# Nine small transfers move from ScalarE's queue to GpSimd's, and ScalarE begins with a copy of one zero

## The chip, the cores and the metric

The kernel runs on one core of a Trainium2 chip. A core has TensorE (matrix products, called PE in the profile), VectorE (DVE), ScalarE (ACT), GpSimd (POOL) and SyncE (SP, which here only issues DMAs), each with its own instruction stream, tied together by semaphores. DMAs are issued by an engine and carried out by the core's 16 DMA engines. The metric is the device time of one execution, in microseconds (us). "Landing" is the moment at which a transfer's semaphore is complete.

## What is computed

The reference is an attention layer with a paged key and value cache, added to its input, and a small product per sequence chosen by an index. 32 sequences of 32 tokens with 512 features, 32 query heads and 8 key heads of 128:

```python
q = einsum('bsd,ed->bse', x, Wq); k = ...Wk; v = ...Wv
q = rope(rmsnorm(q, q_norm_w), pos); k = rope(rmsnorm(k, k_norm_w), pos)   # pos = cache_seqlens[:, None] + arange(seqlen)
k_all = concatenate([k_cache[block_table], k]); v_all likewise             # 512 cached keys and 32 new ones
probs = softmax(where(valid, einsum(q, k_all) * SCALE, -1e30))
x = x + einsum(einsum(probs, v_all), Wo)
x = x + einsum('bct,bcd->bdt', x, weights[condition])
```

## The kernel before

Three stages follow one another: `project` (q, k and v of all tokens, to about 300 us of the profile), `attend` (to about 912 us) and `finish` (the output product). The change lies in `project`, in the first things that ScalarE and GpSimd do.

`project` works in units of one tile of 128 tokens (8 tiles) by one chunk of 512 output columns (12 chunks): 96 units. The first chunk is half of v, then come two chunks of k, then q, then the rest of v. fp32 products are made of three products of split numbers: each operand is cast to a high part (ScalarE), and VectorE subtracts to get the low part. A unit has 12 matrix products, four slices of the features by three (L403 to L405). The order of each engine's work is written out by hand, unit by unit, in a function `step` for each engine, with semaphore waits between them.

The start is special. SyncE issues the first weights and the first half of x in four pieces each, in turn (L308, L309), then the second half of x in four (L311), then 1 MB of weights of the next chunk (L313) and small things for the attention stage (L316 to L319). TensorE multiplies zeros as a warm-up (L377), then makes the first four units together, one quarter of the features at a time (L381), as the quarters come in: ScalarE casts weights (L436) and x (L438), VectorE subtracts (L541, L543). Then ScalarE casts the second half of x (L441) and VectorE subtracts it (L546).

Only then VectorE waits for `small_in`, on which the eight small transfers of ScalarE's queue count: four pieces of the positions `pos_i`, `slot_of_p`, `inv`, and the two norm weights in `wb`. From them it computes the angles (L548 to L561), later the tables for the rotation (L579 to L582, which end with the semaphore `tab` at 2). In between it splits the next chunk's weights (L595). GpSimd has nothing to do until then: it sets a constant (L493), copies row numbers (L184), waits for `tab` at 2, issues the first four gathers of cached values (L178), and starts on its share of the k and q units: the power -1/2 for the rms norm, `rs` (L501), and half of the rotation (L510). ScalarE's part of a k or q unit is the squares (L451) and the scaling by `rs` out of the PSUM bank (L459), after which the bank is free (`qp_read`). TensorE may start a unit when the bank of three units before has been read (L398), so the fifth unit of the first k chunk waits for L459 of that chunk's first one. The ninth small transfer is the identity matrix `ident`, which TensorE needs for its transposes (L418).

Of the kernel before, what the change touches and what calls it, by code (L numbers as in the profile page):

```python
# [13 lines left out]
P = 128  # L14
B, S, HID = 32, 32, 512
# [8 lines left out]
TILES = TOK // P  # L24
BT = P // S
# [70 lines left out]
class Scope:  # L96
# [3 lines left out]
    def sb(self, name, shape, dt=F32):  # L100
        return self.ctx.enter_context(self.nc.sbuf_tensor(name, shape, dt))
# [4 lines left out]
    def sem(self, name):  # L106
        return self.ctx.enter_context(self.nc.semaphore(name))
# [96 lines left out]
def project(nc, sh, xT, w_all, seq_tile, seq, inv_freq, sidx, q_w, k_w, pages, page_of_chunk, kT, v_c, iota, ident_d, kq_f, v_f):  # L204

    s = Scope(nc)
    sb, sem = s.sb, s.sem
    with s.ctx:
# [10 lines left out]
        ident = sh.ident  # L219
# [5 lines left out]
        pos_i = sb("pos_i", [P, TILES], I32)  # L225
        pos_f = sb("pos_f", [P, TILES])
        inv = sb("inv", [P, D // 2])
        wb = sb("wb", [P, 2, D])
# [13 lines left out]
        ss = sb("ss", [P, 2, 4])  # L242
        ms = sb("ms", [P, 2, 4])
        rs = sb("rs", [P, 2, 4])
        minus_half = sb("minus_half", [P, 4])

        v_out = [sh.q_raw.rearrange("p a (b n) -> p (a b) n", n=NC_), sh.wo_raw[:, 0, :, :]]
        warm = sh.v_raw[:, 1, VCH - 1, 0:NC_]
# [6 lines left out]
        small_in, ident_in, page_cast = sem("small_in"), sem("ident_in"), sem("page_cast")  # L255
# [12 lines left out]
        const_set, table_step, warm_set, wb_set = sem("const_set"), sem("table_step"), sem("warm_set"), sem("wb_set")  # L268
# [153 lines left out]

        @block.scalar
        def _(act):
            for bl in range(BT):
                src = seq_tile[bl * TILES:(bl + 1) * TILES].partition_broadcast(S)
                act.dma_start(pos_i[bl * S:(bl + 1) * S, :], src).then_inc(small_in, 16)
            act.dma_start(sh.slot_of_p[:, :], sidx).then_inc(small_in, 16)
            act.dma_start(inv[:, :], inv_freq.partition_broadcast(P)).then_inc(small_in, 16)
            act.dma_start(wb[:, 0, :], q_w.partition_broadcast(P)).then_inc(small_in, 16)  # L430
            act.dma_start(wb[:, 1, :], k_w.partition_broadcast(P)).then_inc(small_in, 16)
            act.dma_start(ident[:, :], ident_d).then_inc(ident_in, 16)

            for k in range(KC):
                act.wait_ge(w0_in[k], 16)
                nc.scalar.copy(w_hi[0][:, k, :], w_raw[:, 0, k, :]).then_inc(w0_hi_done, 1)  # L436
                act.wait_ge(x_in[k], 16)
                nc.scalar.copy(x_hi[:, k, halves[0]], x_raw[:, k, halves[0]]).then_inc(x_hi_done, 1)  # L438
# [51 lines left out]

        @block.gpsimd
        def _(pool):
            nc.gpsimd.memset(minus_half[:, :], -0.5).then_inc(const_set, 1)  # L493
            pool.wait_ge(const_set, 1)

# [551 lines left out]
def program(nc, xT, x_tok, w_all, woT, seq, seq_tile, pages, page_of_chunk, cond, q_w, k_w, kT, v_c, mix, inv_freq, sidx, iota, eye, out):  # L1047

    kq_f = nc.dram_tensor("kq_fresh", [B, D, HK * S + HK * P], F32).ap()
    v_f = nc.dram_tensor("v_fresh_all", [B, S, HK * D], F32).ap()  # L1050
    o_f = nc.dram_tensor("heads_out", [B, D, (HK - KEPT) * P], F32).ap()
    sh = Shared(nc)
    with sh.ctx:
        project(nc, sh, xT, w_all, seq_tile, seq, inv_freq, sidx, q_w, k_w, pages, page_of_chunk, kT, v_c, iota, eye, kq_f, v_f.rearrange("b s c -> (b s) c"))
        late = Late(nc)
        with late.ctx:
            attend(nc, sh, late, kT, v_c, kq_f, v_f, o_f, woT)
            finish(nc, sh, late, x_tok, woT, cond, mix, o_f, out)
# [41 lines left out]
```

## Time and profile before

| | us |
|---|---|
| median of three runs | 1100.66 (1099.54 to 1100.8) |
| the profiled execution | 1098.93 |
| its span | 1096.9 |
| TensorE busy in it | 1081.5 (99%) |
| VectorE busy | 837.3 (76%) |
| ScalarE busy | 757.8 (69%) |
| GpSimd busy | 630.8 (58%) |

The span runs from the first to the last instruction; what lies around it took 2.03 us in the profiled execution. TensorE is busy nearly all the time, at a granted clock of 1.00, the upper one of its two levels (2.4 GHz), so the interest is in its few idle microseconds: how long it waits, where, and on whom.

### The profile page before, as it was taken

What the parts mean: (1) busy time and instruction counts of PE and PEld (TensorE: products, weight loads), DVE (VectorE), ACT (ScalarE), POOL (GpSimd) and SP (SyncE); (2) the same over time, 40 slices, a digit from 0 to 9 for tenths busy, and PEclk for the clock granted to TensorE, in tenths of its full rate; (3) what the DMA queues carried; (4) which work ended last, traced back from release to release, by engine and by line L of the source; (5) the groups of instructions that cost most, each with busy time, mean ns of one, the idle gap of its engine ahead of it and who ended that gap; (6) DMA issues with size and microseconds to landing.
All of it is one profiled execution on the core that took longest, in us unless ns stands there. A gap on an engine that the chain in (4) does not pass through costs nothing. (4 is left out here: it accounts for less than half of the span.)

```text
span 1096.9 us, 27055 instructions
## 1 busy us (share of the span) xinstructions
PE 1081.5 (99%) x7448; PEld 968.1 (88%) x7448; DVE 837.3 (76%) x1736; ACT 757.8 (69%) x1741; POOL 630.8 (58%) x726
## 2 busy tenths in 40 slices
PE   8999999999989999999999999999999999999998
PEld 6788888888879999999999999999999997888886
DVE  6798888888658888888888888888888875555555
ACT  5477777777569999999898999899998891000000
POOL 0699999999746857576666666665756650000000
PEclk9999999999999999999999999999999999999999
DMA  7467333443568888979798888888888834644612
GB/s 247 158 195 211 124 118 122 129 138 96 164 234 287 293 295 279 310 261 324 258 314 261 305 274 299 268 302 276 299 285 281 299 117 139 188 116 115 171 58 76
DMA packets 198138, 238.20 MB, mean 217 GB/s; under 512 B 18387, under 2 KB 162259, under 8 KB 196692
## 3 DMA queue, kind: packets, MB, share of 16 engines
q1 hardware_dynamic: 177218, 170.27, 48.3%
q0 software_dynamic: 18432, 67.12, 17.7%
q10 hardware_dynamic: 2450, 0.37, 0.2%
q8 instruction: 16, 0.26, 0.1%
q14 instruction: 22, 0.18, 0.0%
HBM read 197.84 MB, written 39.85 MB: 217 GB/s over the span
## 5 line engine op out<-in xcount | busy, mean ns | idle before, releaser
L781 PE MATMUL outT<-pT,v_raw 128*128 128x128 f32 x2048 | 270.6, 275 | 0.3 <-ACT o_out L825 0.3
L912 DVE CUSTOM_DVE_ANT_0 score<-scores,mask 128x544 f32<-128x544 f32 x256 | 184.3, 720 | 89.5 <-PE scores L755 78.9
L781 PEld LDWEIGHTS outT<-pT,v_raw 128*128 128x128 f32 x2048 | 248.8, 192 | 0.7 <-ACT o_out L825 0.5
L899 DVE TENSOR_TENSOR lo_area<-k_raw,hi_area 128x544 fp32r<-128x544 f32 x253 | 230.0, 909 | 11.1 <-POOL hi_area L844 11.1
L810 ACT ACTIVATE prob<-score,low_s 128x544 f32<-128x544 f32 x256 | 192.5, 752 | 40.5 <-DVE low_s L912 39.6
L844 POOL TENSOR_SCALAR hi_area<-k_raw 128x544 fp32r<-128x544 f32 x253 | 191.2, 760 | 33.2 <-PE scores L755 18.9
L832 ACT ACTIVATE prob<-prob,rtotal 128x512 f32<-128x512 f32 x256 | 183.1, 715 | 0.0
L178 POOL DMA_INDIRECT v_raw<-in_v_c,row_now x128 | 161.8, 1264 | 36.6 <-issue 25.1
L800 ACT COPY pT<-probsT 128x512 f32<-128x512 f32 x256 | 147.7, 577 | 11.4 <-PE probsT L762 2.8
L762 PE MATMUL probsT<-ident,prob 128*128 128x128 f32 x1024 | 153.2, 272 | 0.0
L510 POOL TENSOR_TENSOR o_raw<-o_raw,v_raw 128x256 f32<-128x256 f32 x160 | 134.3, 858 | 0.3 <-ACT o_raw L459 0.3
L762 PEld LDWEIGHTS probsT<-ident,prob 128*128 128x128 f32 x1024 | 121.7, 140 | 0.3 <-issue 0.2
L501 POOL TENSOR_TENSOR rs<-ms,minus_half 128x4 f32<-128x4 f32 x80 | 103.2, 1290 | 16.3 <-DVE ms L604 9.5
L459 ACT ACTIVATE o_raw<-QP,rs 128x128 f32<-128x128 f32 x320 | 91.2, 373 | 15.9 <-POOL rs L501 15.6
L753 PE MATMUL scores<-hi_area 128*128 128x272 f32 x256 | 90.0, 352 | 3.9 <-DVE low_s L912 2.3
L753 PE MATMUL scores<-hi_area,q_hi_odd 128*128 128x272 f32 x256 | 87.7, 342 | 2.0 <-DVE low_s L912 0.2
L451 ACT ACTIVATE o_raw<-QP 128x512 f32<-128x512 f32 x80 | 48.4, 605 | 53.6 <-PE QP L405 52.8
L184 POOL COPY row_now<-v_row 128x4 int32 (+1 forms) x32 | 6.2, 193 | 124.7 <-PE outT L788 98.9
L403 PE MATMUL QP<-w_hi_odd,x_hi 128*128 128x512 f32 x192 | 76.9, 400 | 0.8 <-ACT o_raw L459 0.8
L405 PE MATMUL QP<-w_hi_odd,x_lo 128*128 128x512 f32 x192 | 75.2, 392 | 0.0
L602 DVE TENSOR_REDUCE ss<-o_raw 128x4 f32<-128x512 f32 x80 | 54.6, 683 | 26.5 <-ACT o_raw L451 25.3
L404 PE MATMUL QP<-w_lo_odd,x_hi 128*128 128x512 f32 x192 | 74.7, 389 | 0.0
(128 smaller groups left out, 2357.4 us busy)
## 6 DMA issues: line engine op xcount, KB each, us to landing
k_raw<-in_kT SPq DMA_DIRECT2D x512, 128.0 KB
kq_fresh<-o_raw SPq DMA_DIRECT2D x80, 256.0 KB, 2.3
q_raw<-kq_fresh SPq DMA_DIRECT2D x32, 512.0 KB, 5.5
heads_out<-o_out SPq DMA_DIRECT2D x32, 384.0 KB
o_raw<-heads_out SPq DMA_DIRECT2D x6, 2048.0 KB, 9.4
wo_raw<-in_w_all SPq DMA_DIRECT2D x11, 1024.0 KB, 5.3
wo_raw<-in_woT SPq DMA_DIRECT2D x8, 1024.0 KB, 11.5
k_raw<-kq_fresh SPq DMA_DIRECT2D x32, 128.0 KB
```

What stands on the lines that cost most here:

```text
L178: nc.gpsimd.indirect_dma_start(sh.v_raw[:, par, c, :], None, v_c, bass.IndirectOffsetOnAxis(sh.row_now[:, par, c:c + 1], 0), bounds_check= ...
L501: nc.gpsimd.tensor_tensor(rs[:, p2, :], ms[:, p2, :], minus_half[:, :], ALU.pow).then_inc(rs_done, 1)
L510: tt = nc.gpsimd.tensor_tensor(o[:, :, a:a + 64], r[:, :, c:c + 64], rope_s[:, qk, tile:tile + 1, a:a + 64].to_broadcast([P, 4, 64]), ALU. ...
L753: nc.tensor.matmul(out, hi, k_hi[:, p4, ks], start=True, stop=False)
L762: tr = nc.tensor.transpose(TPa[:, c * P:(c + 1) * P], prob[:, quad2(v), head(v), c * P:(c + 1) * P], ident[:, :])
L781: mm = nc.tensor.matmul(out, v_raw[:, par, c, hd], pT[:, w.slot(2), c * P:(c + 1) * P], start=(c == 0), stop=False)
L800: nc.scalar.copy(pT[:, v.slot(2), :], TPa[:, :]).then_inc(pt_evac, 1)
L810: nc.scalar.activation(prob[:, quad2(u), head(u), :], score[:, u.slot(2), :], ACT.Exp, bias=low_s[:, u.slot(NS):u.slot(NS) + 1], scale=-1. ...
L832: nc.scalar.activation(part, part, ACT.Copy, scale=rtotal[:, quad2(x), head(x):head(x) + 1]).then_inc(pn_done, 1)
L844: nc.gpsimd.tensor_scalar(k_hi[:, p4, :].rearrange("p (n c) -> p n c", c=PSIZE), k_raw[:, par, :, h * PSIZE:(h + 1) * PSIZE], 1.0, 1.0, AL ...
L899: nc.vector.tensor_tensor(k_lo[:, p4, :].rearrange("p (n c) -> p n c", c=PSIZE), k_raw[:, par, :, h * PSIZE:(h + 1) * PSIZE], k_hi[:, p4, ...
L912: nc.vector.tensor_tensor_reduce(score[:, v.slot(2), :].rearrange("p (a c) -> p a c", a=2), SP_[:, v.slot(2):v.slot(2) + 2, 0:HALF], mask[ ...
```

## The change

The nine DMA issues are taken from the head of ScalarE's stream and put at the head of GpSimd's, before its memset. ScalarE's first work is now a copy of one column of the zeros that VectorE sets for the warm-up, into a new tile `act_first` that nothing reads; it waits for that memset.

```diff
@@ -242,6 +242,7 @@
         rs = sb("rs", [P, 2, 4])
+        act_first = sb("act_first", [P, 1])
         minus_half = sb("minus_half", [P, 4])
@@ -422,15 +423,9 @@
         @block.scalar
         def _(act):
-            for bl in range(BT):
-                src = seq_tile[bl * TILES:(bl + 1) * TILES].partition_broadcast(S)
-                act.dma_start(pos_i[bl * S:(bl + 1) * S, :], src).then_inc(small_in, 16)
-            act.dma_start(sh.slot_of_p[:, :], sidx).then_inc(small_in, 16)
-            act.dma_start(inv[:, :], inv_freq.partition_broadcast(P)).then_inc(small_in, 16)
-            act.dma_start(wb[:, 0, :], q_w.partition_broadcast(P)).then_inc(small_in, 16)
-            act.dma_start(wb[:, 1, :], k_w.partition_broadcast(P)).then_inc(small_in, 16)
-            act.dma_start(ident[:, :], ident_d).then_inc(ident_in, 16)
-
+
+            act.wait_ge(warm_set, 1)
+            nc.scalar.copy(act_first[:, :], warm[:, 0:1])
             for k in range(KC):
@@ -490,6 +485,14 @@
         @block.gpsimd
         def _(pool):
+            for bl in range(BT):
...
+            pool.dma_start(ident[:, :], ident_d).then_inc(ident_in, 16)
             nc.gpsimd.memset(minus_half[:, :], -0.5).then_inc(const_set, 1)
```

The first instructions of ScalarE, at the start of `project`, in the kernel before (`wo_raw` holds the raw weights, `k_raw` the raw x, `hi_area` the weights' high part; the names are those of shared buffers):

```order
L427 DMA pos_i<-in_seq_tile 32x8 x4
L428 DMA slot_of_p<-in_sidx 128x1
L429 DMA inv<-in_inv_freq 128x64
L430 DMA wb<-in_q_w 128x128
L431 DMA wb<-in_k_w 128x128
L432 DMA ident<-in_eye 128x128
L436 ACT_TABLE_LOAD
L436 CAST hi_area<-wo_raw 128x512 [waits w0_in0]
L438 CAST x_hi<-k_raw 128x512 [waits x_in0]
```

and in the changed one:

```order
L428 ACT_TABLE_LOAD
L428 COPY act_first<-v_raw 128x1 [waits warm_set]
L431 CAST hi_area<-wo_raw 128x512 [waits w0_in0]
L433 CAST x_hi<-k_raw 128x512 [waits x_in0]
L431 CAST hi_area<-wo_raw 128x512 [waits w0_in1]
```

The table load now stands first, ahead of the copy and its wait, and no DMA stands before the casts.

GpSimd at the same place, before:

```order
L493 MEMSET minus_half 128x4
L184 COPY row_now<-v_row 128x4 [waits rows_done,const_set]
L178 DMA v_raw<-in_v_c,row_now 128x1024 [waits tab,row_set]
L178 DMA v_raw<-in_v_c,row_now 128x1024 x3
L501 ISA
L501 TENSOR_TENSOR rs<-ms,minus_half 128x4 [waits qp_read,ms_done] x2
```

and in the changed kernel:

```order
L490 DMA pos_i<-in_seq_tile 32x8 x4
L491 DMA slot_of_p<-in_sidx 128x1
L492 DMA inv<-in_inv_freq 128x64
L493 DMA wb<-in_q_w 128x128
L494 DMA wb<-in_k_w 128x128
L495 DMA ident<-in_eye 128x128
L496 MEMSET minus_half 128x4
L184 COPY row_now<-v_row 128x4 [waits rows_done,const_set]
```

The nine DMAs stand ahead of the memset and wait for nothing. What follows the copy of row numbers on GpSimd is as before, and the streams of the other engines are unchanged.

## Rows read from the trace of the kernel before

**Rows 1.** The page: busy us, share of the span, instructions, of each engine

```profile
PE 1081.5 (99%) x7448; PEld 968.1 (88%) x7448; DVE 837.3 (76%) x1736; ACT 757.8 (69%) x1741; POOL 630.8 (58%) x726
```

**Rows 2.** Waits of TensorE, whole span: us in total, times, longest

```profile
PE QP L381 <- ACT x_hi L438: 1.6, 1, 1.6
...
PE QP L403 <- ACT o_raw L459: 0.8, 1, 0.8
PE TP L418 <- DVE o_raw L618: 0.5, 1, 0.5
```

**Rows 3.** Windows: span, then busy (x instructions) of PE, PEld, DVE, ACT, POOL

```profile
200.00:300.00 100.00, 100.00 (x506) 83.80 (x505) 80.05 (x135) 71.50 (x193) 86.05 (x89) 1.00 0.38 120
```

**Rows 4.** Timeline of the start: start us, us, engine, line, instruction, idle before

```profile
1.45 5.42 PE L377 MATMUL TP<-v_raw 128*128 128x512 f32 x8 [1.45 <-DVE v_raw L538]
...
5.86 1.28 ACT L436 ACT_TABLE_LOAD   x1 [5.86 <-issue]
...
7.68 0.61 ACT L438 CAST x_hi<-k_raw 128x512 fp32r<-128x512 f32 x1
...
8.44 1.15 PE L381 MATMUL QP<-hi_area,x_hi 128*128 128x512 f32 x4 [1.57 <-ACT x_hi L438]
...
16.68 1.07 PE L381 MATMUL QP<-hi_area,x_hi 128*128 128x512 f32 x4
```

**Rows 5.** DMA issues, one by one: size, us to landing (issued 0.73, 1.19, 3.56, 3.57, 7.38)

```profile
wo_raw<-in_w_all SPq DMA_DIRECT2D x1, 256.0 KB, 3.8
...
k_raw<-in_xT SPq DMA_DIRECT2D x1, 256.0 KB, 4.7
...
wo_raw<-in_w_all SPq DMA_DIRECT2D x1, 256.0 KB, 7.6
...
wb<-in_q_w ACTq DMA_DIRECT2D x1, 64.0 KB, 7.5
...
wo_raw<-in_w_all SPq DMA_DIRECT2D x1, 1024.0 KB, 10.9
...
DMA to landing us min/median/max: 8.6/8.8/8.8
```

The last of these rows is that of L311, the four pieces of x's second half.

**Rows 6.** Timeline of 13 to 18 us, ScalarE and VectorE

```profile
14.26 1.96 ACT L441 CAST x_hi<-k_raw 128x512 fp32r<-128x512 f32 x3 [0.16 <-DMA k_raw<-in_xT]
...
14.13 2.81 DVE L546 TENSOR_TENSOR x_lo<-k_raw,x_hi 128x512 fp32r<-128x512 f32 x4 [0.21 <-ACT x_hi L441]
16.86 0.17 DVE L548 CAST pos_f<-pos_i 128x8 f32<-128x8 int32 x1
```

**Rows 7.** Timeline of 33 to 43 us, the first k units

```profile
33.28 0.69 DVE L582 TENSOR_TENSOR v_raw<-k_raw,wb 128x512 f32<-128x512 f32 x1
...
34.97 1.24 POOL L178 DMA_INDIRECT v_raw<-in_v_c,row_now  x1 [7.85 <-DVE v_raw L582]
36.51 1.00 POOL L178 DMA_INDIRECT v_raw<-in_v_c,row_now  x1 [0.30 <-issue]
...
41.34 1.14 ACT L459 ACTIVATE o_raw<-QP,rs 128x128 f32<-128x128 f32 x4 [4.46 <-POOL rs L501]
...
42.54 0.50 PE L403 MATMUL QP<-w_hi_odd,x_hi 128*128 128x512 f32 x1 [0.85 <-ACT o_raw L459]
```

**Rows 8.** DMA queues, 0 to 30 us: ScalarE's queue, packets, MB, share of 16 engines

```profile
q10 hardware_dynamic: 912, 0.23, 3.4%
```

**Rows 9.** Lines L178 (ns min/median/max) and L994 (4 KB transfers on ScalarE's queue)

```profile
L178 POOL DMA_INDIRECT v_raw<-in_v_c,row_now x128: 1003/1127/1654, 35.0 to 886.4; - x128
...
DMA to landing us min/median/max: 1.5/2.4/6.2
```

**Rows 10.** SyncE's queue in 3:5 and 7:9 us; GB/s in 40 slices of 970:975

```profile
q1 hardware_dynamic: 194, 0.36, 77.9%
...
q1 hardware_dynamic: 394, 0.72, 93.3%
...
GB/s 0 0 0 0 0 0 0 0 0 41 111 172 168 225 209 217 172 180 311 332 348 348 340 348 352 340 356 336 332 328 295 291 295 287 295 279 299 287 287 287
```

More of the change, by code:

```diff
@@ L492, in _ @@
         def _(pool):
+            for bl in range(BT):
+                src = seq_tile[bl * TILES:(bl + 1) * TILES].partition_broadcast(S)
+                pool.dma_start(pos_i[bl * S:(bl + 1) * S, :], src).then_inc(small_in, 16)
+            pool.dma_start(sh.slot_of_p[:, :], sidx).then_inc(small_in, 16)
+            pool.dma_start(inv[:, :], inv_freq.partition_broadcast(P)).then_inc(small_in, 16)
+            pool.dma_start(wb[:, 0, :], q_w.partition_broadcast(P)).then_inc(small_in, 16)
+            pool.dma_start(wb[:, 1, :], k_w.partition_broadcast(P)).then_inc(small_in, 16)
+            pool.dma_start(ident[:, :], ident_d).then_inc(ident_in, 16)
             nc.gpsimd.memset(minus_half[:, :], -0.5).then_inc(const_set, 1)
```

## The prediction

> **What bounds the kernel now.** I read the busy times first. TensorE is busy 1081.5 of 1096.9 us [rows 1], so only its idle time can be won, and what counts is which of its waits comes last. Its list of waits [rows 2] has two near the change: 1.6 us before the first real product, until ScalarE has cast x (L438), and 0.8 us in the first K chunk (L403), until ScalarE has read a bank with the rms scale (L459). After them, beside 0.5 us before a transpose (L418), TensorE is busy without a gap, 100.00 of the 100 us from 200 to 300 us, for one [rows 3]. Whatever time TensorE has when it leaves the wait at L403 it carries to the end; a gain made before that wait is kept only if the wait moves too.
>
> The start [rows 4]: ScalarE issues nine DMAs until just before 5.86 us, loads its table for 1.28 us, casts weights and then x until 8.29 us; TensorE, whose warm-up ends at 6.87 us, waits from there to 8.44 us. The data were there sooner: the first weight piece was issued at 0.73 us and took 3.8 us, x was issued at 1.19 us and took 4.7 us [rows 5], so they landed at 4.53 and 5.89 us.
>
> Then who makes L459 wait. VectorE splits x until about 16.9 us, computes angles and tables without a pause worth naming from 16.86 us [rows 6] to 33.28 + 0.69 = 33.97 us; GpSimd, which waits for the tables, issues four gathers from 34.97 us, computes the first powers, and ScalarE scales at 41.34 us, TensorE goes on at 42.54 us [rows 7]. This chain has GpSimd and VectorE in it and no TensorE result that came last: GpSimd idles 7.85 us for VectorE, ScalarE 4.46 us for GpSimd, TensorE 0.85 us for ScalarE.
>
> **Part 1, the table load and the casts.** The load moves from 5.86 us to ScalarE's first moment, 0.73 us, and ends near 2.0 us; the new copy of 128x1 waits for a memset that ends at 1.39 us, and is priced under the shortest scale by L459, 1.14 / 4 = 0.29 us. Both end before 2.4 us, two microseconds before any data land, so they cost nothing. The first cast of x can then run at 5.89 to 6.50 us instead of 7.68 to 8.29. TensorE cannot use all of that, since its warm-up holds it until 6.87 us: it starts up to 8.44 - 6.87 = 1.57 us sooner. Twelve groups of products follow at 0.91 us a group; the last quarter's weights land at 3.56 + 7.6 = 11.2 us [rows 5] and its x 1.4 us later, before that quarter's new start at 16.68 - 1.57 = 15.1 us [rows 4], so the 1.57 us hold through the first four units.
>
> They do not reach the end. TensorE came to L403 at 42.54 - 0.85 = 41.69 us [rows 7]; it would come at 41.69 - 1.57 = 40.12 us and wait there for the same chain until 42.54 us: 2.42 us in place of 0.85. **Gain from this part alone: 0.**
>
> **Part 2, what moves the chain.** Its head on VectorE needs two things. One is the last x transfers: they take 8.8 us each [rows 5], ScalarE's casts of them end at 14.26 + 1.96 = 16.22 us with waits for DMA before, and VectorE's four subtractions run from 14.13 us back to back [rows 6]. A freer ScalarE gives nothing there, as its casts wait for data. The other is small_in, the eight small transfers; before, the last of them (k_w, issued at 4.17 us) was in hand by then.
>
> The traffic of the nine small transfers was 912 packets that took 3.4% of 30 us, 1.02 us on each DMA engine [rows 8], all of it issued before the last x pieces. If all of it stood behind them, x would land 1.02 us sooner; if it all still stood ahead, 0. GpSimd issues them one by one until about 13 us, so only the last two or so (256 of some 900 packets, 28%) fall behind x: 0.28, say 0.3 us. This is nearer the lower end because the first seven are still issued before the last x has landed.
>
> **Part 3, the nine issues on GpSimd.** Until 26.62 us GpSimd has nothing else but a memset of 0.10 us, so its own time is free. No DMA of this plain kind is issued by GpSimd in the trace; the nearest rows are its gathers. One takes 1.00 us and 0.30 us pass before the next, the first takes 1.24 us and starts 34.97 - 33.97 = 1.0 us after its release [rows 7]. So: 0.73 + 1.0 + 1.24 + 7 x 1.31 = 12.1 us is when the eighth is issued. For the landing I take the 4 KB transfers at the end of the kernel, 2.4 us from issue [rows 9], some 2.1 us after the issue ends: 14.2 us. That is 2.7 us ahead of 16.86, so small_in stays hidden. The slowest gather row is 1.65 us [rows 9]; at 1.65 + 0.30 the eighth is issued at 0.73 + 1.0 + 8 x 1.95 = 17.3 us, less the last pause of 0.3, and lands at 19.1 us: 2.3 us late. Bounds of this part: 0 and +2.3 us; I take 0, since the four gathers that ran one after another on an otherwise quiet GpSimd, as here, are the 1.00 us ones. The identity (the ninth) is first needed at 48 us.
>
> **Sum.** 0 - 0.3 + 0 = -0.3 us. The profiled execution took 1098.93 us (span 1096.9 and 2.03 around it): 1098.6 after. The median of the three runs is 1100.66, 1.73 above the profiled one; carried over, **1100.4 us**. Own bounds: 1100.66 - 1.02 = 1099.6 to 1100.66.
>
> **Weighed against the skill.** The landings show in what order small and large transfers got through: the fourth weight piece (SP, issued 3.56) landed after 7.6 us, q_w (ScalarE, issued 3.57) after 7.5 us [rows 5], as if both queues stood in one line. The Trainium skill, "DMA: Bandwidth & Descriptors", Queues, rings and completion order, says that every DMA engine takes turns between the queue rows it has work for, one packet at a time. By that a small transfer of a queue with little in it passes a long one, small_in would stay near 14 us and the sum would be -0.3; one line for all would give the rival below. The trace's two rows speak for one line, but for ScalarE's and SP's queues only.
>
> **Rival 1, slower: small_in is late.** From the point where the last of the eight lands after 16.86 us, each microsecond passes in full to 42.54 us and to the end, because the wait at L403 is already the last. In one line with SP's transfers, k_w issued near 12 us stands behind the 1 MB of weights, issued at 7.38 us and landed 10.9 us later [rows 5], at 18.3 us: 1.4 us late; behind the 256 KB of L319, issued at 11.10 us, 0.7 us more, at the 0.37 MB per us of 7 to 9 us (0.72 MB in 2 us) [rows 10]: 2.1 us late, 1102.8 us. The slow issue of part 3 gives 2.3 us, 1103.0 us; both together more. Against it: 2.7 us of margin, 0.34 us for each of eight issues. The Trainium skill, "SBUF — State Buffer", Who interferes with whom, has a rule of the same sign: while VectorE copies, casts or does a tensor-scalar operation in a two-port mode, GpSimd cannot write DMA descriptors, while a subtraction of two tensors does not shut it out. From 1.4 to 16.86 us VectorE runs only such subtractions, so by that rule this rival does not come from VectorE; no row here shows a plain GpSimd DMA beside them.
>
> **Rival 2, faster: the transfers' slow start goes.** The data queue moved 0.36 MB in 3 to 5 us and 0.72 MB in 7 to 9 us [rows 10], and the turn lies about 1 us after ScalarE's last issue. If two engines issuing at once was the cause, 3 to 7 us would bring about 0.75 MB more, 2 us of transfer; x lands and the chain starts about 2 us sooner, within the 2.42 us that TensorE can use: 1098.2 to 1098.7 us. Against it: after an idle stretch at 971 us, with SP alone issuing, the rate starts at 111 to 225 GB/s too before it reaches 311 [rows 10], though there for only some 1.2 us.
>
> **Rival 3: TensorE's earlier start counts at the end,** 1100.66 - 1.57 = 1099.1 us. It needs a chain that hangs on TensorE; [rows 7] show each link waiting for another engine.
>
> **Rival 4: the change does nothing,** because the load is not placed first or data land no sooner: 1100.7 us. The order of the instructions shows it first.
>
> **How the numbers follow.** Forecast 57%; rival 1 25% (15% of it over 2.2 us, 10% under); rival 2 8% (6% of it over 2.2 us); rival 3 5%; rival 4 5%. About 0.2%, 2.2 us, is what a measurement of this kernel can tell from no change. Faster by more: 6, and 1 for chance, 7%. Slower by more: 15%. Within: 78%. The range, 1098.7 to 1103.2 us, takes in rival 3, the milder end of rival 2 and both prices of rival 1.
>
> **What would show it.** Right: the table load near 0.8 us; the first L381-type product near 6.9 us; its later stop in the first K chunk grown from 0.85 to about 2.1 us; VectorE's angles starting between 15.9 and 16.9 us, gathers near 34.7, TensorE leaving its stop near 42.2 us; GpSimd's DMAs 1.0 us each, the last before 13.5 us. Wrong: angles after 17 us with an idle VectorE before them (rival 1); a data queue near 0.7 MB in 3 to 5 us (rival 2); a TensorE stop that stays at 0.85 us while the end comes sooner (rival 3).

## The result, and the profile after

| us | before | changed |
|---|---|---|
| median, six runs each | 1100.1 (1098.27 to 1101.72) | 1092.39 (1090.86 to 1094.43) |
| span of the profiled execution | 1096.9 | 1089.8 |

The ratio is 0.9932 [0.9916, 0.9947]: faster by 0.7%, where 1100.4 us and a range of 1098.7 to 1103.2 us were predicted. The head of the page, which answers to [rows 1]:

```profile
PE 1074.5 (99%) x7448; PEld 966.3 (89%) x7448; DVE 813.3 (75%) x1736; ACT 761.4 (70%) x1742; POOL 665.3 (61%) x735
```

TensorE's busy time fell by 7.0 us with the same products. Less idle time at the start would not lower it; VectorE's fell by 24 us and GpSimd's rose by 34.5 us, with nine small DMAs moved. So two things have to be read: the start, and a place where VectorE and GpSimd exchange time.

**The start.** The timeline of the changed kernel, 0 to 19 us (columns as in [rows 4]):

```profile
0.72 1.28 ACT L428 ACT_TABLE_LOAD   x1 [0.72 <-PEq L1097]
1.25 2.27 POOL L490 DMA_DIRECT2D pos_i<-in_seq_tile  x4 [0.82 <-POOLq L1097]
...
5.66 0.56 POOL L495 DMA_DIRECT2D ident<-in_eye  x1
5.83 0.62 ACT L433 CAST x_hi<-k_raw 128x512 fp32r<-128x512 f32 x1 [0.79 <-DMA k_raw<-in_xT]
...
6.59 1.16 PE L382 MATMUL QP<-hi_area,x_hi 128*128 128x512 f32 x4
...
13.49 0.62 ACT L431 CAST hi_area<-wo_raw 128x512 fp32r<-128x512 f32 x1 [3.19 <-DMA wo_raw<-in_w_all]
...
15.66 2.79 DVE L549 TENSOR_TENSOR x_lo<-k_raw,x_hi 128x512 fp32r<-128x512 f32 x4
18.37 0.17 DVE L551 CAST pos_f<-pos_i 128x8 f32<-128x8 int32 x1
```

The table load is first, x is cast at 5.83 us, and TensorE's first real product starts at 6.59 us in place of 8.44 us. GpSimd's last issue ends at 6.22 us, each taking 0.56 to 0.60 us, and VectorE's angles begin right behind its own subtraction, without a wait for `small_in`. But that subtraction begins at 15.66 us, before at 14.13 us [rows 6]. The last pieces of x came later, and the whole chain behind them with it. Nor was it x alone: the fourth piece of the first weights, cast at 11.16 us before, is cast at 13.49 us, after a wait of 3.19 us. The timeline of 30 to 44 us, the same kernel:

```profile
30.71 0.50 PE L404 MATMUL QP<-w_hi_odd,x_hi 128*128 128x512 f32 x1 [1.03 <-DVE w_lo_odd L598]
...
36.44 1.11 POOL L178 DMA_INDIRECT v_raw<-in_v_c,row_now  x1 [7.80 <-DVE v_raw L585]
...
43.91 0.50 PE L404 MATMUL QP<-w_hi_odd,x_hi 128*128 128x512 f32 x1 [2.00 <-ACT o_raw L454]
```

TensorE now stops for 2.00 us in the first k chunk, and for 1.03 us at the head of the same chunk, for weights that VectorE splits later; it leaves at 43.91 us, 1.37 us later than in [rows 7]. What held x is seen in the DMA queues of 9 to 11 us (packets, MB, share of 16 engines). Before:

```profile
q1 hardware_dynamic: 309, 0.56, 73.1%
q10 hardware_dynamic: 308, 0.13, 23.1%
```

After:

```profile
q0 software_dynamic: 75, 0.13, 80.0%
q1 hardware_dynamic: 155, 0.28, 41.5%
```

75 packets of GpSimd's queue (q0) have recorded times that add up to 80% of 16 engines for 2 us: 0.8 x 32 / 75 = 0.34 us each. On ScalarE's queue (q10) 308 packets with the same 0.13 MB took 0.231 x 32 / 308 = 0.024 us each. The two shares after make 121.5%, more than the engines have, so the records of packets overlap: 0.34 us is how long a packet stood in the record, and not engine time shown to be taken from x. What is plain is that in these 2 us the data queue moved half of what it had moved.

**Where the 7 us came from.** Once per batch of the attention stage (8 units, one per key head) VectorE makes a mask, so the mask's starts are a clock of that stage. Views of the tile `mask`, its lines alone; before:

```profile
L907 DVE TENSOR_SCALAR mask<-key,seq_f x31: 473/474/866, 327.5 to 887.0; 128x512 f32<-128x512 f32 x31
```

After:

```profile
L910 DVE TENSOR_SCALAR mask<-key,seq_f x31: 478/481/1374, 328.8 to 879.7; 128x512 f32<-128x512 f32 x31
```

(The columns: ns min/median/max, first and last start in us.) The first mask is 1.3 us later, the last 7.3 us sooner; what follows the last mask takes 209.9 us before and 210.1 us after. So 30 batches took 559.5 us before and 550.9 us after: 18.65 and 18.36 us each. Single masks from VectorE's timeline show that this is no even shrinking. Before, of 640 to 700 us:

```profile
643.29 0.48 DVE L907 TENSOR_SCALAR mask<-key,seq_f 128x512 f32<-128x512 f32 x1
...
662.26 0.47 DVE L907 TENSOR_SCALAR mask<-key,seq_f 128x512 f32<-128x512 f32 x1
...
681.04 0.47 DVE L907 TENSOR_SCALAR mask<-key,seq_f 128x512 f32<-128x512 f32 x1
```

After, of the same stretch:

```profile
641.29 0.48 DVE L910 TENSOR_SCALAR mask<-key,seq_f 128x512 f32<-128x512 f32 x1
...
659.55 0.48 DVE L910 TENSOR_SCALAR mask<-key,seq_f 128x512 f32<-128x512 f32 x1
...
677.82 0.48 DVE L910 TENSOR_SCALAR mask<-key,seq_f 128x512 f32<-128x512 f32 x1
```

Before, the steps are 18.97 and 18.78 us here, and in every fourth batch or so 18.08; after, 20 of the 30 steps are 18.25 to 18.27 us. The instructions are the same. Below, batches of about 18.27 us are called short, those of 18.77 and 18.97 us long, and a run of long ones with an 18.08 us one here and there a mix. (Each kernel has one trace, so what is said of its batches is of one execution.) The costliest groups of both pages name who gave way: VectorE's subtraction that makes a unit's low part of the cached keys (columns as the page's part 5: count, busy, mean ns, idle before). Before:

```profile
L899 DVE TENSOR_TENSOR lo_area<-k_raw,hi_area 128x544 fp32r<-128x544 f32 x253 | 230.0, 909 | 11.1 <-POOL hi_area L844 11.1
```

After:

```profile
L902 DVE TENSOR_TENSOR lo_area<-k_raw,hi_area 128x544 fp32r<-128x544 f32 x253 | 206.4, 816 | 29.1 <-POOL hi_area L847 29.0
```

The place in the code: in each unit GpSimd casts the keys to their high part (L844), VectorE subtracts (L899) and later reads the scores against the mask (L912). In some units GpSimd also issues a gather for the next batch (L178), and in every fourth it scales 32 probabilities of each of four heads (`prob_fresh`, L861). One batch before, timeline of 709 to 713 us:

```profile
709.21 0.72 DVE L912 CUSTOM_DVE_ANT_0 score<-scores,mask 128x544 f32<-128x544 f32 x1 [0.95 <-PE scores L755]
...
709.40 1.13 POOL L178 DMA_INDIRECT v_raw<-in_v_c,row_now  x1 [0.27 <-issue]
...
710.52 1.65 DVE L899 TENSOR_TENSOR lo_area<-k_raw,hi_area 128x544 fp32r<-128x544 f32 x1
...
710.57 0.41 POOL L861 TENSOR_TENSOR prob_fresh<-prob,rtotal 128x128 f32<-128x128 f32 x1
...
710.94 0.65 POOL L844 TENSOR_SCALAR hi_area<-k_raw 128x544 fp32r<-128x544 f32 x1
...
712.09 0.71 DVE L912 CUSTOM_DVE_ANT_0 score<-scores,mask 128x544 f32<-128x544 f32 x1
```

The same place after, 723 to 728 us:

```profile
723.94 0.72 DVE L915 CUSTOM_DVE_ANT_0 score<-scores,mask 128x544 f32<-128x544 f32 x1 [0.94 <-PE scores L758]
...
724.14 1.11 POOL L178 DMA_INDIRECT v_raw<-in_v_c,row_now  x1 [0.27 <-issue]
...
725.25 1.03 DVE L902 TENSOR_TENSOR lo_area<-k_raw,hi_area 128x544 fp32r<-128x544 f32 x1
...
725.28 0.41 POOL L864 TENSOR_TENSOR prob_fresh<-prob,rtotal 128x128 f32<-128x128 f32 x1
...
725.65 1.14 POOL L847 TENSOR_SCALAR hi_area<-k_raw 128x544 fp32r<-128x544 f32 x1
...
726.21 0.71 DVE L915 CUSTOM_DVE_ANT_0 score<-scores,mask 128x544 f32<-128x544 f32 x1
```

In both, VectorE's subtraction starts 1.31 us after the score. The gather ends 1.32 us after it before, and 1.31 us after. In what follows an operation "stands" when its record is longer than the operation alone takes, beside work of the other of the two engines. Before, VectorE stands through `prob_fresh` and the cast (1.65 us where the operation alone takes about 0.70), and the next score starts 2.88 us after the last. After, it gets in between the two; then the cast stands (1.14 in place of 0.65 us), and the score follows after 2.27 us. Neither engine shows a semaphore wait. The Trainium skill, "SBUF — State Buffer", Who interferes with whom, says that an operation of VectorE with two inputs in SBUF contends with one of GpSimd that reads SBUF, and that the order of issue decides who stands. The trace agrees that one of the two is held up, VectorE's subtraction or GpSimd's cast: the pair (1.65, 0.65) becomes (1.03, 1.14). Who came first cannot be read from the start times here, as the subtraction starts 0.05 us ahead of `prob_fresh` before and 0.03 us ahead after.

So there was an idea at this point, not yet shown: gathers 20 ns shorter tip a tie. In the trace the first gather behind each copy of row numbers takes 1.13 us before and 1.11 us after, and the very first of all 1.24 [rows 7] and 1.11 us.

### The profile page after: what moved, and what is told of

The parts are those of the page before. It is cut to its first block and busy times, and to the rows that moved or that the text cites. A ratio compares the mean times of both kernels' runs of the same rounds, so it can differ in the third digit from the quotient of the medians.

```text
span 1089.8 us, 27056 instructions
## 1 busy us (share of the span) xinstructions
PE 1074.5 (99%) x7448; PEld 966.3 (89%) x7448; DVE 813.3 (75%) x1736; ACT 761.4 (70%) x1742; POOL 665.3 (61%) x735
## 5 line engine op out<-in xcount | busy, mean ns | idle before, releaser
L902 DVE TENSOR_TENSOR lo_area<-k_raw,hi_area 128x544 fp32r<-128x544 f32 x253 | 206.4, 816 | 29.1 <-POOL hi_area L847 29.0
L847 POOL TENSOR_SCALAR hi_area<-k_raw 128x544 fp32r<-128x544 f32 x253 | 198.9, 790 | 36.3 <-PE scores L758 19.4
L178 POOL DMA_INDIRECT v_raw<-in_v_c,row_now x128 | 180.9, 1413 | 35.5 <-issue 21.8
L756 PE MATMUL scores<-hi_area,q_hi_odd 128*128 128x272 f32 x256 | 85.5, 334 | 0.2 <-DVE low_s L915 0.2
L758 PE MATMUL scores<-hi_area,q_lo_odd 128*128 128x272 f32 x256 | 73.8, 288 | 0.0
```

The lines of the kernel that those rows point to most:

```text
L178: nc.gpsimd.indirect_dma_start(sh.v_raw[:, par, c, :], None, v_c, bass.IndirectOffsetOnAxis(sh.row_now[:, par, c:c + 1], 0), bounds_check= ...
L756: nc.tensor.matmul(out, hi, k_hi[:, p4, ks], start=True, stop=False)
L847: nc.gpsimd.tensor_scalar(k_hi[:, p4, :].rearrange("p (n c) -> p n c", c=PSIZE), k_raw[:, par, :, h * PSIZE:(h + 1) * PSIZE], 1.0, 1.0, AL ...
L902: nc.vector.tensor_tensor(k_lo[:, p4, :].rearrange("p (n c) -> p n c", c=PSIZE), k_raw[:, par, :, h * PSIZE:(h + 1) * PSIZE], k_hi[:, p4, ...
```

## The experiments

Each ratio is against the kernel before on the same chip, whose medians were 1097.76, 1097.87, 1098.81 and 1098.34 us in the four sets. "Batch" is the mean of the 30 steps between masks; "mean L899" that of the subtraction's 253 instructions, whatever its line number; "gather" the first behind each copy of row numbers; "leaves" when TensorE leaves its stop in the first k chunk. A "plain" DMA is one with fixed addresses, as against the indirect one of a gather.

| kernel | ratio [95%] | span | leaves | batch | mean L899, ns | gather |
|---|---|---|---|---|---|---|
| before | 1 | 1096.9 | 42.54 | 18.65 | 909 | 1.13 |
| changed | 0.9932 [0.9916, 0.9947] | 1089.8 | 43.91 | 18.36 | 816 | 1.11 |
| e1 | 1.0003 [0.999, 1.0015] | 1094.9 | 42.72 | 18.57 | 887 | 1.13 |
| e2 | 0.995 [0.9931, 0.9968] | 1091.3 | 43.31 | 18.39 | 820 | 1.11 |
| e3 | 0.9996 [0.9985, 1.0007] | 1094.8 | 41.68 | 18.56 | 891 | 1.13 |
| e4 | 0.999 [0.9979, 1.0001] | 1093.7 | 47.27 | 18.34 | 819 | 1.11 |
| e5 | 0.9932 [0.9915, 0.9948] | 1089.4 | 42.88 | 18.35 | 814 | 1.10 |
| e6 | 0.9935 [0.9919, 0.9952] | 1088.6 | 42.53 | 18.38 | 814 | 1.10 |
| e7 | 1.0025 [1.0016, 1.0035] | 1098.3 | 43.11 | 18.67 | 913 | 1.13 |
| e8 | 0.9911 [0.9894, 0.9927] | 1087.8 | 42.05 | 18.35 | 814 | 1.10 |
| e9 | 1.0023 [1.0011, 1.0035] | 1102.8 | 42.96 | 18.82 | 939 | 1.10 |
| e10 | 0.9916 [0.9896, 0.9937] | 1086.5 | 42.03 | 18.36 | 818 | 1.10 |
| e11 | 0.9937 [0.9917, 0.9956] | 1090.3 | 43.14 | 18.42 | 817 | 1.13 |
| e12 | 0.9981 [0.9969, 0.9994] | 1094.4 | 42.22 | 18.62 | 900 | 1.13 |
| e13 | 0.9922 [0.9903, 0.9941] | 1087.9 | 42.03 | 18.36 | 818 | 1.10 |
| e14 | 0.9963 [0.9945, 0.9981] | 1089.4 | 41.77 | 18.38 | 830 | 1.11 |
| e15 | 0.9938 [0.9921, 0.9955] | 1090.5 | no stop | 18.43 | 815 | 1.11 |

### Which half of the change, e1 to e4

**e1** makes the copy of one zero alone; the nine DMAs stay on ScalarE, behind it.

```diff
+            act.wait_ge(warm_set, 1)
+            nc.scalar.copy(act_first[:, :], warm[:, 0:1])
             for bl in range(BT):
```

> Only the copy (and with it the table load) goes to the front of ScalarE; the nine DMAs stay on ScalarE's queue, behind it. The changed kernel's gain of 0.68% lies in the attention stage, where 8 units take 18.27 us instead of 18.77. Theory Q (the nine transfers on GpSimd's software queue, ahead of the gathers, decide the pattern): 0.999 to 1.001 of before, period near 18.77 us. Theory S (ScalarE's stream, which begins with the table load, decides): 0.993, period 18.27 us. Theory C (any small change of the start or of the code's place picks one of two patterns): either, with no rule.

Measured: no difference. The nine DMAs now follow the copy and hold ScalarE's first cast until 6.93 us, so TensorE begins only 0.22 us sooner, at 8.22 us. The stop in the first k chunk grew from 0.85 to 1.23 us and was left at 42.72 us.

**e2** moves the nine DMAs alone; the table load stays where the first cast puts it.

```diff
-            act.dma_start(ident[:, :], ident_d).then_inc(ident_in, 16)
...
+            pool.dma_start(ident[:, :], ident_d).then_inc(ident_in, 16)
```

> Only the nine DMAs move to GpSimd; no copy is added, so the table load comes after no DMA on ScalarE, at its first cast. Theory Q: 0.993 of before, period 18.27 us in the attention stage. Theory S: 1.000. Theory C: either. The start should be the same as in the changed kernel within 0.2 us, since the table load then stands first anyway.

Measured: faster by 0.5%, with the start still late (43.31 us, stop 2.01 us; 69 packets of q0 took 66.2% of 9 to 11 us). The start is not within 0.2 us of the changed kernel's, as was expected, but 0.6 us sooner. The gain is that of the DMAs on GpSimd, and not that of an earlier start.

**e3** makes the copy, and issues the nine on SyncE behind x's last pieces.

```diff
-            act.dma_start(ident[:, :], ident_d).then_inc(ident_in, 16)
...
+            sp.dma_start(ident[:, :], ident_d).then_inc(ident_in, 16)
```

> The nine DMAs go to SyncE's queue, behind its eight pieces of x, with the copy first on ScalarE as in the changed kernel: ScalarE is freed of them and GpSimd is not given any. Theory Q: 1.000 (+ up to 2 us if the small transfers land after VectorE wants them), period 18.77 us. Theory S: 0.993, period 18.27 us. Theory C: either.

Measured: TensorE leaves at 41.68 us, 0.86 us before the kernel before and 2.23 us before the changed one, and the total does not differ. Two more readings. SyncE alone moved 0.66 MB in 5 to 7 us where before had 0.33 MB. And `small_in` was last: VectorE waited 1.83 us for `wb`, which is the mechanism of the slower rival, here hidden inside a start that is sooner as a whole.

**e4** leaves ScalarE's nine and lets GpSimd issue nine more of the same sizes into tiles that nothing reads.

```diff
+            pool.dma_start(dump[:, 3, :], k_w.partition_broadcast(P)).then_inc(dump_in, 16)
+            pool.dma_start(dump[:, 4, :], ident_d).then_inc(dump_in, 16)
+            pool.wait_ge(dump_in, 16 * 9)
```

> ScalarE keeps its nine DMAs; GpSimd issues nine more of the same shapes into tiles that nothing reads, at its head. Theory Q: 0.993 of before, period 18.27 us, although ScalarE's stream is that of before. Theory S: 1.000, period 18.77 us. Theory C: either.

Measured: 0.999 and not the expected 0.993. The start is 4.7 us later, and the total no longer than before. The attention stage has the short batches, and 30 of them take 9.2 us less. Start and stage are two separate effects of DMAs on GpSimd, here of opposite sign. (The profiled execution, 1095.68 us, was one of the faster ones; the median is 1097.17.)

### One DMA is enough, e5 to e8 and e12

**e5** is the kernel before and one DMA of 0.5 KB on GpSimd at 27.7 us, where GpSimd is idle, into a tile that nothing reads.

```diff
             place_rows(nc, sh, 0, 0)
+            pool.dma_start(dump[:, :], sidx).then_inc(dump_in, 16)
+            pool.wait_ge(dump_in, 16)
```

> The kernel before, plus one plain DMA of 0.5 KB (128x1) that GpSimd issues in its idle time at 26 us, just ahead of the first four gathers, into a tile nothing reads. So far both kernels with plain DMAs on GpSimd ahead of the gathers had isolated gathers of 1.11 us and batches of 18.27 us, the three without had 1.13 and 18.5 to 18.8 us. Theory K (one plain DMA on GpSimd is enough, whatever its size): gathers of 1.11 us, 0.992 to 0.994 of before, since the start is untouched. Theory N (number or volume of descriptors counts): 1.13 us, 1.000.

Measured: 0.9932, the whole gain of the change, with the start nearly that of the kernel before (TensorE leaves its stop 0.34 us later). GpSimd's timeline of 20 to 40 us:

```profile
27.69 0.77 POOL L517 DMA_DIRECT2D dump<-in_sidx  x1
35.45 1.10 POOL L178 DMA_INDIRECT v_raw<-in_v_c,row_now  x1 [6.99 <-DVE v_raw L585]
```

The first gather takes 1.10 us, and did take 1.24 us [rows 7].

**e6** is the same with the identity, 64 KB.

```diff
-            pool.dma_start(dump[:, :], sidx).then_inc(dump_in, 16)
+            pool.dma_start(dump[:, :], ident_d).then_inc(dump_in, 16)
```

> As the one before it, but the one added DMA has the shape of the identity, 128x128, with rows of 512 B. Theory K: 1.11 us, 0.992 to 0.994 of before. Theory N: 1.13 us and 1.000, or different from the tiny one's result.

Measured: the same as e5. The size does not matter.

**e7** gives GpSimd nine more instructions at its head that are no DMAs.

```diff
+            for _i in range(9):
+                nc.gpsimd.memset(dump[:, _i, :], 0.0)
```

> The kernel before with nine more memsets of 128x4 at GpSimd's head and no DMA there: GpSimd's stream is longer by nine instructions, so all that follows lies elsewhere in memory, its queue is as before. Theory K and N: gathers 1.13 us, 1.000 of before. Theory P (the place of GpSimd's loop in memory counts): 1.11 us and 0.993.

Measured: 1.0025, no gain but a small loss, with gathers of 1.13 us. It is not that GpSimd's stream is longer or starts otherwise. It has the long batches a little more often (18.67 us); a mix is not the same in every kernel.

**e12** adds one more gather of the kernel's own kind, 512 KB into a tile that nothing reads, at the same place as e5.

```diff
+            nc.gpsimd.indirect_dma_start(dump[:, :], None, v_c, bass.IndirectOffsetOnAxis(sh.row_now[:, 0, 0:1], 0),
+                                         bounds_check=PAGES * PSIZE - 1).then_inc(dump_in, 16)
+            pool.wait_ge(dump_in, 16)
```

> The kernel before plus one more gather of the same size and kind (128 rows of 4 KB) into a tile that nothing reads, where the tiny plain DMA stood. If it takes a DMA of the plain kind to shorten the later gathers: 1.13 us, 1.000 of before. If any DMA on this queue does it: 1.10 us, 0.993.

Measured: 0.9981, gathers of 1.13 us and the mix. The 0.2% that is left is clear of noise by a little and stays unexplained. It has a new tile, a semaphore and a wait at the end as e5 has, so these are not what helps there, and neither is one DMA more; it has to be a plain one.

**e8** joins e3's start with e5's one DMA.

```diff
+            sp.dma_start(ident[:, :], ident_d).then_inc(ident_in, 16)
...
+            pool.dma_start(dump[:, :], sidx).then_inc(dump_in, 16)
+            pool.wait_ge(dump_in, 16)
```

> The kernel with the nine transfers on SyncE's queue, behind x (start: TensorE leaves its wait in the first k chunk at 41.68 us, 2.2 us sooner than the changed kernel), plus the one tiny DMA on GpSimd. Theory K: both add up, gathers 1.11 us, 0.990 to 0.993 of before, ahead of the changed kernel by up to 2 us. Theory N: 1.13 us, 0.9996 as without the tiny DMA.

Measured: 1089.56 us, 0.9911, the lowest ratio of all, 1.75 us under e5 on the same chip; the intervals of e5, e10 and the changed kernel overlap with it. Even here `wb` was waited for, 2.19 us, until 16.53 us.

### The tie itself, e9 to e11 and e13

These touch no data. An increment of a semaphore that nothing waits for delays the gather, and what GpSimd does behind it, by some 0.08 us.

**e9** is e5 with one increment ahead of each batch's first gather.

```diff
                         waits(pool, pool_passed, [(sh.row_set, b + 1), (quad_done, x.quad(-(h // QUAD)))])
+                        for _i in range(1 if h == 1 else 0):
+                            pool.sem_inc(pool_passed, 1)
```

> The fast kernel with one tiny GpSimd DMA (1091.3 us, gathers 1.10 us), plus one more semaphore increment in GpSimd's stream ahead of the first of each batch's four gathers, some 30 to 60 ns of its sequencer; no data is touched. Theory R (the pattern of a batch is decided by whether that gather ends before or after VectorE's subtraction L899 asks for the shared port, a matter of 10 to 20 ns): the gather ends 30 to 60 ns later, the slow pattern of 18.77 us comes back or, if the delay carries it past the tie, a third pattern appears: not 0.9932. Theory D (the plain DMA makes GpSimd's work cheaper as such, and the sum of the savings is the gain): 0.993 as without the increment, within 0.001.

Measured: 1.0023 where e5 had 0.9932: 0.0091 of 1098 is 10 us, for 31 increments. (The profiled execution, 1104.88 us, was the slowest of ten.) From the fifth step to the 27th every batch takes 18.78 to 18.81 us. Timeline of 526.5 to 530 us:

```profile
526.70 0.72 DVE L917 CUSTOM_DVE_ANT_0 score<-scores,mask 128x544 f32<-128x544 f32 x1 [0.94 <-PE scores L758]
...
526.97 1.10 POOL L178 DMA_INDIRECT v_raw<-in_v_c,row_now  x1 [0.35 <-issue]
...
528.01 1.69 DVE L904 TENSOR_TENSOR lo_area<-k_raw,hi_area 128x544 fp32r<-128x544 f32 x1
...
528.10 0.40 POOL L866 TENSOR_TENSOR prob_fresh<-prob,rtotal 128x128 f32<-128x128 f32 x1
...
528.47 0.65 POOL L847 TENSOR_SCALAR hi_area<-k_raw 128x544 fp32r<-128x544 f32 x1
```

The gather is short (1.10) but ends 1.37 us after the score's start, and VectorE stands 1.69 us.

**e10** is e5 with three increments.

```diff
+                        for _i in range(3 if h == 1 else 0):
+                            pool.sem_inc(pool_passed, 1)
```

> As the one before it with three increments, 100 to 180 ns. Theory R: VectorE's subtraction takes the port clearly first in that place, so this place alone would cost it nothing, and what the batch then takes is open (18.27 us or less if this is the only race). Theory D: 0.993.

Measured: 0.9916. After the first three steps every batch takes 18.25 to 18.29 us, until the last three. Timeline of 519 to 522 us:

```profile
518.92 0.72 DVE L917 CUSTOM_DVE_ANT_0 score<-scores,mask 128x544 f32<-128x544 f32 x1 [0.94 <-PE scores L758]
...
519.35 1.10 POOL L178 DMA_INDIRECT v_raw<-in_v_c,row_now  x1 [0.50 <-issue]
...
520.24 0.92 DVE L904 TENSOR_TENSOR lo_area<-k_raw,hi_area 128x544 fp32r<-128x544 f32 x1
...
520.48 0.93 POOL L866 TENSOR_TENSOR prob_fresh<-prob,rtotal 128x128 f32<-128x128 f32 x1
...
521.39 0.64 POOL L847 TENSOR_SCALAR hi_area<-k_raw 128x544 fp32r<-128x544 f32 x1
```

Now the gather ends 1.53 us after the score's start, the subtraction is 0.24 us ahead of `prob_fresh` and takes 0.92 us, and `prob_fresh` stands, 0.93 in place of 0.41 us. Two increments more than e9, and 12 us less.

**e11** is the kernel before with three increments and no DMA.

```diff
+                        for _i in range(3 if h == 1 else 0):
+                            pool.sem_inc(pool_passed, 1)
```

> The kernel before with the three increments and no added DMA, gathers 1.13 us. Theory R: the time follows the order at the port, as in the run with three increments and the tiny DMA, within 0.002 of it, whatever a gather costs. Theory D: 1.000 or slower, as GpSimd only gets more to do.

Measured: 0.9937 with gathers of 1.13 us, 0.0021 above e10, where 0.002 at most was expected. Its batches are short, 18.28 to 18.31 us over most of the stage, and the subtraction takes 0.92 us with `prob_fresh` standing, as in e10. The gain needs no shorter gather and no DMA; it needs another timing at this place.

**e13** is e8 with three increments.

```diff
+                        for _i in range(3 if h == 1 else 0):
+                            pool.sem_inc(pool_passed, 1)
```

> All three finds together: the nine transfers on SyncE behind x (start some 1 to 2 us sooner than the changed kernel's), one tiny plain DMA on GpSimd (gathers 1.10 us), three increments ahead of each batch's first gather (every batch 18.27 us). 0.989 to 0.992 of before; no worse than the changed kernel less 2 us.

Measured: 0.9922, within e8's interval; 0.989 to 0.992 was expected, and 2 us less than the changed kernel, of which only 0.001 (1.1 us) is seen. A second way to short batches gives nothing more. That the start and the short batches add up fits e8 and this kernel, but the intervals are too wide to show it.

### What delays x, e14 and e15

Two theories of the late x: that GpSimd's wide transfers (64 KB, 128 packets of 512 bytes) hold the DMA engines, or that any of its small ones do. **e14** issues the six small ones on GpSimd and the three of 64 KB on SyncE; **e15** the other way round.

```diff
+            sp.dma_start(wb[:, 1, :], k_w.partition_broadcast(P)).then_inc(small2_in, 16)
+            sp.dma_start(ident[:, :], ident_d).then_inc(ident_in, 16)
...
+            pool.dma_start(inv[:, :], inv_freq.partition_broadcast(P)).then_inc(small_in, 16)
```

> As the changed kernel, but the three 64 KB transfers (two norm weights, identity) go on SyncE's queue behind x; GpSimd keeps the four positions, slot_of_p and inv. Theory W (the start was late because the 75 packets of the three wide ones held the DMA engines in 9 to 11 us): TensorE leaves its wait in the first k chunk at 41.5 to 42.5 us instead of 43.9, gathers stay 1.11 us, 0.990 to 0.993 of before. Theory A (any transfers of GpSimd's queue beside x do it, or GpSimd's issue as such): 43.5 us or later, 0.994.

```diff
+            sp.dma_start(inv[:, :], inv_freq.partition_broadcast(P)).then_inc(small2_in, 16)
...
+            pool.dma_start(wb[:, 1, :], k_w.partition_broadcast(P)).then_inc(small_in, 16)
+            pool.dma_start(ident[:, :], ident_d).then_inc(ident_in, 16)
```

> The reverse: the three 64 KB transfers on GpSimd's queue, the six smaller ones on SyncE's behind x. Theory W: as late as the changed kernel or later for x (43.5 to 44.5 us), gathers 1.11 us, 0.993 to 0.995. Theory A: about half way, 42.5 to 43.3 us.

Measured: neither half alone delays x. In e14 TensorE leaves its stop at 41.77 us, as the first theory has it, but by that theory e15 would be late. VectorE's angles start at 16.24 us in e14 and at 15.12 us in e15, 18.37 us in the changed kernel. GpSimd's queue took 11.3% of 9 to 11 us in e14, and 16.2% of 7 to 9 us in e15, not 80%. Both theories fall. Both kernels have mostly short batches in their traces. But e14's eight runs spread from 1091.24 to 1096.57 us and its ratio, 0.9963, is above the 0.990 to 0.993 that the first theory gave; its trace is of one of the three fastest, so the batches of the slower ones are not known. In e15 TensorE runs through the first k chunk with no stop, and the total is still that of the changed kernel: its batches are a little longer (18.43 us).

## Why the prediction was wrong

**Part 1, the table load and the casts: as predicted.** The load ran at 0.72 us, TensorE began at 6.59 us (predicted 6.9), and nothing of that reached the end. In the changed kernel the late loads took it back ahead of the stop already (TensorE came there at 43.91 - 2.00 = 41.91 us, 41.69 before). e3, where x is not late, shows the step by itself: TensorE comes to the stop at 41.68 - 1.81 = 39.87 us, predicted 40.12, and waits there. The first start was 1.85 us sooner, not 1.57: the warm-up's end (6.87 us) is modelled, and the next product overlaps it.

**Part 2, what moves the chain: wrong sign.** Predicted -0.3 us, since small traffic would fall behind x; measured +1.37 us at the end of the stop. The working took a small packet to cost the same on any queue. Its recorded time was 0.024 us on ScalarE's queue and 0.34 us on GpSimd's beside the loads, and the data queue moved 0.28 MB in place of 0.56. With the last of the nine issued by 6.22 us and the last piece of x's second half only by 7.29 us, none of them fell behind x, so by the working's own rule the 0.3 us would have been near 0. The earlier stop of TensorE, 1.03 us for `w_lo_odd`, is that same delay handed on by VectorE.

**Part 3, nine issues on GpSimd: free, as predicted, though mis-sized.** An issue took 0.56 to 0.60 us and not 1.31 with its pause; the last ended at 6.22 us, predicted before 13.5. `small_in` was never waited for in the changed kernel: k_w landed 8.5 us after its issue at 5.12 us, at 13.6 us, while x's subtraction ended at 18.37 us. The rule of the Trainium skill that was weighed there ("SBUF — State Buffer", Who interferes with whom), that a subtraction does not keep GpSimd from writing descriptors, agrees with the trace: L494's issue ran beside L544's subtraction (5.07 to 5.76 us), L495's mostly beside none, and both took 0.56 us. The page "DMA: Bandwidth & Descriptors" of the Trainium skill (Queues, rings and completion order) has the DMA engines take turns between queues, and the trace agrees that the small transfers did not stand in one line with SyncE's: k_w was there at 13.6 us, ahead of x's second half, which is cast from 15.01 us. What it cost x was the surprise.

**Sum of the start:** predicted -0.3; measured +1.26 us where the first mask of the attention stage starts. Alone that would have made the kernel about 1101.4 us, inside the range. The 1.26 is known only to a microsecond or so: from the stop to the first mask it is 283.8 us in e12 and 286.2 us in e5, whose edits leave what lies between alone. That the forecast and the result are both below the time before is chance: the start, for which the forecast was made, became longer.

**The step that failed** is the sentence "Whatever time TensorE has when it leaves the wait at L403 it carries to the end". It took the 560 us of the attention stage to be of fixed length, from one window with TensorE 100.00 of 100 us busy [rows 3]. That window lies ahead of the stage. The list of waits of which [rows 2] shows three lines has one of the stage as its first, TensorE waiting for VectorE to have read the scores (L912), so "without a gap" did not hold there:

```profile
PE scores L753 <- DVE low_s L912: 2.5, 5, 0.9
```

Within the stage, 300 to 880 us, the windows view says this of the kernel before (us, then busy time and count of PE, PEld, DVE, ACT and POOL, granted clock, DMA share, GB/s):

```profile
300.00:880.00 580.00, 574.03 (x4954) 547.90 (x4953) 478.63 (x1136) 520.00 (x1132) 375.14 (x461) 1.00 0.85 285
```

And of the changed one:

```profile
300.00:880.00 580.00, 575.12 (x5024) 554.17 (x5023) 460.79 (x1151) 530.39 (x1148) 413.54 (x467) 1.00 0.86 289
```

TensorE is busy for 99% of both, at the same clock, with 4954 products in the one and 5024 in the other: its busy time stretches with its waits, and only the count tells the two apart. It was paced, at 18.65 or at 18.36 us a batch, and did not pace. The stage gave -8.54 us; with +1.26 at its start and +0.18 behind its last mask that is -7.10, the difference of the two spans.

**What is shown of the cause.** One plain DMA on GpSimd, of 0.5 or of 64 KB, brings the gain with the start left nearly alone (e5, e6); other work on GpSimd's stream does not (e7, e12), nor does the other part of the change (e1), nor the removal of the nine from ScalarE (e3). The gain lies in how GpSimd's gather, `prob_fresh` and cast fall against VectorE's subtraction: with e5's DMA kept, one increment undoes it (e9); three bring it back (e10); and without any DMA three bring it too (e11).

The same place can be read in every batch of every trace, in 28 of the 31 (the first two and the last have the gather elsewhere). The subtraction starts 1.31 us after the score in all of them; what differs is when the gather ends:

| kernels | gather ends after the score's start, us: medians (range) | batches of 28 in which the subtraction takes over 1.6 us |
|---|---|---|
| e5, e6, e8 | 1.290 (1.284 to 1.310) | 0, 0, 0 |
| changed, e2, e4, e14, e15 | 1.300 to 1.304 (1.294 to 1.318) | 0, 1, 0, 3, 0 |
| before, e1, e3, e7, e12 | 1.326 (1.309 to 1.346) | 21, 16, 16, 22, 19 |
| e9 | 1.368 (1.363 to 1.383) | 26 |
| e10, e13 | 1.525 (1.520 to 1.548) | 0, 0 |
| e11 | 1.561 (1.556 to 1.578) | 0 |

So where the gather ends before the subtraction starts, VectorE hardly ever stands; where it ends 0.01 to 0.07 us after, it mostly does; and 0.2 us after, `prob_fresh` stands in its place. At 1.326 us both outcomes come with the same recorded times, so near the tie the end of the gather shifts the odds and does not settle a batch. The link from a plain DMA to this is that the gather of this place is 0.02 to 0.03 us shorter in every kernel with a plain DMA on GpSimd and in none without, while it starts 0.19 to 0.20 us after the score in both (the kernels with increments apart).

**The rivals.** The slower one, a late `small_in`, did not come in the changed kernel but is real: e3 and e8 show it, 1.83 and 2.19 us, with the nine behind x on SyncE. The faster one, a slow start of the transfers that two issuing engines cause, is seen in e3, with 0.66 MB in 5 to 7 us and x's subtraction at 11.40 in place of 14.13 us, but in the changed kernel 0.38 MB moved in 5 to 7 us in place of 0.33. The faster outcome came from none of the rivals; a stage 300 us behind the edit was in no case of the list.

**Still open.** Why a gather is shorter once GpSimd has issued one plain DMA. Why the packets of all nine on GpSimd have recorded times of 80% of the engines in 2 us, and those of six of them 11%, of the other three 16%: the interaction was measured and not explained. And that the 0.025 us by which the gather ends sooner in the changed kernel are what decides there is not tested by a step of that size; it is borne out by the table and by the larger steps of e9 to e11.

## What to carry to other kernels

Before a stage is taken as fixed, look at the time of its single trips: more than one length in one loop (here 18.08, 18.77 and 18.97 us of identical work) can mean that a tie is decided anew each trip, and then an edit far away can shift the mix by more than the edit itself is worth (here 8.5 us against 1.3 us). A mean duration of a VectorE operation far above its shortest, with no wait to show for it, is a sign (909 ns against some 700). Break such a tie on purpose, with a small offset on one engine or another order of its instructions, measure on both sides of it, and judge other edits only from there.

## What was not expected of the hardware

- In the loaded 9 to 11 us a packet of GpSimd's plain DMAs has a recorded time of 0.34 us, one of ScalarE's queue 0.024 us, for the same 0.13 MB, and the data queue moved half as much beside it.
- The first gather behind each copy of row numbers is 0.02 to 0.03 us shorter, and the very first 1.10 or 1.11 in place of 1.24 us, once a plain DMA has been issued on GpSimd, even of 0.5 KB. A further gather does not do that to the later ones. The three gathers right behind the first are not shorter (1.00 and 1.01 us before; 1.03 and 1.01 us in the changed kernel).
- With SyncE alone issuing at the start the data queue moved 0.66 MB in 5 to 7 us (e3), 0.33 MB with ScalarE issuing beside it, and 0.38 to 0.49 MB with GpSimd (changed, e2, e14, e15).
- 31 increments of a semaphore, 0.08 us each, moved the total up by 10 us, and 93 moved it back.
